# Softmax reciprocals of an attention kernel: from VectorE to GpSimd and ScalarE

**Profiler page.** One profiled execution on the slowest core, in us unless ns is written; L12 is line 12 of the kernel. 1 busy time (PEld: TensorE's weight loads), 2 busy tenths in 40 slices (PEclk: granted clock), 3 DMA queues, 4 the chain that ended last, 5 costly groups with the idle time before them and its releaser, 6 DMA issues.

```text
span 1479.1 us, 37124 instructions; the slowest of 8 cores (1464.9 to 1479.1 us)
## 1 busy us (share of the span) xinstructions
PE 1298.5 (88%) x14677; PEld 608.4 (41%) x14677; DVE 801.5 (54%) x1275; ACT 684.3 (46%) x705; POOL 36.7 (2%) x62
## 2 busy tenths in 40 slices
PE   3899999999999999899798787897897896977796
PEld 1444444444444446444344343343344342322232
DVE  5735546544211126655765665755756656566557
ACT  1322122121111100577577576676676675885550
POOL 1000000000000000000000000000000000000000
PEclk9999999999999999999899799898998998997998
DMA  9334143251333320000001000000000000045866
GB/s 252 93 58 100 29 101 93 37 86 22 67 90 93 93 64 15 16 3 17 2 2 31 2 2 17 2 2 17 2 2 16 2 17 2 2 76 145 159 181 184
DMA packets 31302, 81.17 MB, mean 55 GB/s; under 512 B 3744, under 2 KB 3872, under 8 KB 31008
## 3 DMA queue, kind: packets, MB, share of 16 engines
q1 hardware_dynamic: 23184, 50.37, 12.0%
q0 software_dynamic: 7520, 28.31, 11.5%
q10 hardware_dynamic: 432, 0.10, 0.0%
HBM read 90.31 MB, written 16.78 MB: 72 GB/s over the span
## 4 chain that ended last, share of the span: by engine, by line
PE 71%; DVE 16%; issue 8%; ACT 3%; DMA 1%; DVEq 0%; ACTq 0%; POOL 0%; SPq 0%; POOLq 0%
PE sc L552 15%; PE pf L599 9%; PE sc L576 8%; PE sc L643 7%; DVE rs L920 7%; PE av L663 6%; PE pf L607 6%; DVE rs L919 4%; PE av L552 4%; PE sm L552 4%; PE pf L629 4%; PE av L576 4%; PE sm L682 3%; ACT ex L752 2%; DVE kk L837 1%
## 5 line engine op out<-in xcount | busy, mean ns | idle before, releaser
L752 ACT ACTIVATE ex<-sc,bias 128x1024 bf16<-128x1024 f32 x544 | 575.1, 1111 | 320.1 <-PE sc L643 318.9
L663 PE MATMUL av<-ex,vv 128*32 128x512 bf16 (+3 forms) x2560 | 183.7, 368 | 65.4 <-DVE ex L893 61.5
L552 PE MATMUL sc<-xn,wgu 128*128 128x512 bf16 x1024 | 228.8, 381 | 6.8 <-ACT xn L715 4.0
L599 PE MATMUL pf<-xn,wqk_s 128*32 128x512 bf16 (+1 forms) x2736 | 207.7, 406 | 17.9 <-DVE kk L837 17.6
L643 PE MATMUL sc<-qq,kk 64*128 64x512 bf16 (+3 forms) x1280 | 194.6, 364 | 13.6 <-ACT ex L752 10.1
L552 PEld LDWEIGHTS sc<-xn,wgu 128*128 128x128 bf16 x1024 | 99.8, 98 | 126.2 <-issue 9.8
L607 PE MATMUL pf<-wv,xn 128*32 128x256 bf16 (+1 forms) x3200 | 129.2, 283 | 24.7 <-DVE vv L852 24.3
L643 PEld LDWEIGHTS sc<-qq,kk 64*128 64x128 bf16 x1280 | 56.3, 95 | 160.0 <-issue 153.6
L663 PEld LDWEIGHTS av<-ex,vv 128*32 128x32 bf16 x2560 | 68.9, 100 | 128.2 <-issue 92.8
L682 PE MATMUL sm<-ex,ones_s 128*32 128x512 bf16 (+3 forms) x1280 | 117.2, 369 | 0.1
L576 PE MATMUL sc<-h,wd 128*128 128x512 bf16 x528 | 115.8, 379 | 0.0
(11 more groups left out here) (86 smaller groups left out, 968.8 us busy)
## 6 DMA issues: line engine op xcount, KB each, us to landing
wgu<-wgu POOLq DMA_DIRECT2D x24, 512.0 KB, 5.2
xo<-x_own SPq DMA_DIRECT2D x16, 512.0 KB, 16.2
xr<-x_oth SPq DMA_DIRECT2D x16, 512.0 KB, 5.3
g_spill<-ag SPq DMA_DIRECT2D x32, 256.0 KB, 2.4
gs<-g_spill SPq DMA_DIRECT2D x32, 256.0 KB, 7.1
xs<-x_t SPq DMA_DIRECT2D x32, 256.0 KB, 8.1
out_t<-os SPq DMA_DIRECT2D x32, 256.0 KB, 4.9
wd<-wd POOLq DMA_DIRECT2D x8, 768.0 KB, 7.8
```

What stands on the lines that cost most here:

```text
L552: mm = tensor.matmul(dst, wgu[hc % 4][:, first + ec * 128:first + (ec + 1) * 128], xn_group(q)[:, ec, :], start=(ec == 0), stop=(ec == EC ...
L599: mm = tensor.matmul(dst[lane, :], wqk[:, at0 + lane.start:at0 + lane.stop], xn_group(g)[:, ec, :], start=(ec == 0), stop=(ec == EC - 1))
L663: mm = tensor.matmul(av[32 * t:32 * t + 32, q0:q0 + w], vv[p // 2 % 2][:, slot, p % 2 * 128 + 32 * t:p % 2 * 128 + 32 * t + 32], ex[k % 8] ...
L752: scalar.activation(ex[k % 8][:], sc[k % 2][:], AF.Exp, scale=SM, bias=bias[:, NJ * p + j:NJ * p + j + 1]).then_inc(exp_done, 1)
```

**Old kernel.**

| what | value |
|---|---|
| measured time, median of 3 | 1480.29 us (1479.92 to 1614.39) |
| the profiled execution: its own time | 1480.67 us |
| its span, slowest core (core 6) | 1479.1 us (cores 1464.9 to 1479.1) |
| granted TensorE clock, mean | 0.949 of full speed on core 6 |
| TensorE busy | 1298.5 us, 88% |
| VectorE busy | 801.5 us, 54% |
| ScalarE busy | 684.3 us, 46% |
| GpSimd busy | 36.7 us, 2% |
| chain that ended last | TensorE 71%, VectorE 16%, idle issue 8%, ScalarE 3% |

**Task.**

```python
xn = layernorm(x)
q, k = xn @ Wq + pos, xn @ Wk + pos        # per head, 64 lanes
v = xn @ Wv
attn = softmax(where(causal, q k^T / sqrt(1024), -max))
s = (attn @ v) @ Wo
g = silu((silu(xn @ wg^T) * (xn @ wu^T)) @ wd^T)   # hidden 3072
out = x + s * g
```

**Modification.** The sums are now copied out over all 128 partitions (each half of `sm` copied to the other half of `den`, then added), so that `den` holds every sum on the partitions where it is needed. For the first seven pairs GpSimd raises `den` to the power -1 in place, once a block. For the last pair ScalarE does it as Ln and then Exp with scale -1, between the exponentials of the steps. The product into `ao` follows four batches after the sums are out, where it was two before, and the output projections in the last pair start two batches later.

```diff
+SUMMED_IN = {}
...
+        SUMMED_IN[_group[-1] // 2 + 2] = block_of(_k)
...
-           range(END_B + 7, NBATCH), [END_B + 7, END_B + 13, END_B + 24])
+           range(END_B + 9, NBATCH), [END_B + 9, END_B + 15, END_B + 26])
...
+                def reciprocal(blk):                       # GpSimd
+                    d = den[blk % 2]
+                    gpsimd.wait_ge(sm_read, blk + 1)
+                    gpsimd.tensor_tensor(d[:], d[:], minus[:, 0:1].broadcast_to([128, 512]), ALU.pow
+                                         ).then_inc(rs_done, 1)
+
                 for p in range(1, NP):
...
+                    if p >= 2:
+                        reciprocal(NJ * (p - 2) + 3)
+                    for j in range(3):
+                        reciprocal(NJ * (p - 1) + j)
                 gpsimd.wait_ge(fill_full, kq_ready(NP - 1))
                 gpsimd.dma_start(out=wo, in_=wo_rows).then_inc(wo_landed, 16)
+                reciprocal(NJ * (NP - 2) + 3)
...
+                def log_sum(blk):                          # ScalarE
+                    d = den[blk % 2]
+                    scalar.wait_ge(sm_read, blk + 1)
+                    scalar.activation(d[:], d[:], AF.Ln).then_inc(ln_done, 1)
+
+                def reciprocal(blk):
+                    d = den[blk % 2]
+                    scalar.wait_ge(ln_done, blk - NJ * (NP - 1) + 1)
+                    scalar.activation(d[:], d[:], AF.Exp, scale=-1.0).then_inc(inv_done, 1)
...
+                    if k % 2 == 1:
+                        b = k // 2
+                        if SUMMED_IN.get(b - 1, -1) >= NJ * (NP - 1):
+                            log_sum(SUMMED_IN[b - 1])
+                        if SUMMED_IN.get(b - 2, -1) >= NJ * (NP - 1):
+                            reciprocal(SUMMED_IN[b - 2])
+                log_sum(NP * NJ - 1)
+                reciprocal(NP * NJ - 1)
...
                 def sums_out(k):                           # VectorE
...
-                        vector.wait_ge(rs_done, 2 * (blk - 1))
-                    vector.tensor_copy(d, sm[64:128, :]).then_inc(sm_copied, 1)
-                    vector.wait_ge(sm_copied, blk + 1)
-                    vector.tensor_tensor(d, sm[0:64, :], d, ALU.add).then_inc(sm_read, 1)
-
-                def reciprocals(blk):
-                    d = den[blk % 2][0:64, :]
-                    vector.wait_ge(sm_read, blk + 1)
-                    if blk >= 1:
-                        vector.wait_ge(ao_done, blk)
-                    vector.reciprocal(rs[0:64, :], d).then_inc(rs_done, 1)
-                    vector.reciprocal(rs[64:128, :], d).then_inc(rs_done, 1)
+                        vector.wait_ge(ao_done, blk - 1)
+                    vector.tensor_copy(d[0:64, :], sm[64:128, :]).then_inc(sm_copied, 1)
+                    vector.tensor_copy(d[64:128, :], sm[0:64, :]).then_inc(sm_copied, 1)
+                    vector.wait_ge(sm_copied, 2 * (blk + 1))
+                    vector.tensor_tensor(d[:], sm[:], d[:], ALU.add).then_inc(sm_read, 1)
...
-                    for blk in inverted:
-                        block_scaled(blk)
-                    for blk in summed:
-                        reciprocals(blk)
-                    summed, inverted = [], summed
+                    if b - 4 in SUMMED_IN:
+                        block_scaled(SUMMED_IN[b - 4])
```

More of the change, by code:

```diff
@@ L356, in build_program @@
     den = [at(f"den{i}", XR + 8192 + 2048 * i, [512], F32) for i in range(2)]
-    rs = at("rs", XR + 12288, [512], F32)
     sq = [at(f"sq{i}", a, [512]) for i, a in enumerate(
@@ L371, in build_program @@
     powers = at("powers", SMALL + 1152, [4], F32)
+    minus = at("minus", SMALL + 3424, [1], F32)
     norm = at("norm", SMALL + 1184, [4], F32)
@@ L429, in build_program @@
         sm_done, sm_copied, sm_read = sem("sm_done"), sem("sm_copied"), sem("sm_read")
-        av_read, rs_done, ao_done = sem("av_read"), sem("rs_done"), sem("ao_done")
+        inv_done = sem("inv_done")
+        av_read, ln_done, rs_done, ao_done = (sem("av_read"), sem("ln_done"), sem("rs_done"),
+                                              sem("ao_done"))
         g_landed, xt_landed = sems("g_landed", 8), sems("xt_landed", 8)
@@ L490, in _ @@
                 gpsimd.memset(powers[:], -0.5).then_inc(powers_set, 1)
-                gpsimd.wait_ge(powers_set, 1)
+                gpsimd.memset(minus[:], -1.0).then_inc(powers_set, 1)
+                gpsimd.wait_ge(powers_set, 2)
                 for n in range(4):
@@ L905, in sums_out @@
                     blk = block_of(k)
-                    d = den[blk % 2][0:64, :]
+                    d = den[blk % 2]
                     vector.wait_ge(sm_done, SUM_GROUP[k] + 1)
                     if blk >= 2:
-                        vector.wait_ge(rs_done, 2 * (blk - 1))
-                    vector.tensor_copy(d, sm[64:128, :]).then_inc(sm_copied, 1)
-                    vector.wait_ge(sm_copied, blk + 1)
-                    vector.tensor_tensor(d, sm[0:64, :], d, ALU.add).then_inc(sm_read, 1)
-                def reciprocals(blk):
-                    d = den[blk % 2][0:64, :]
-                    vector.wait_ge(sm_read, blk + 1)
-                    if blk >= 1:
-                        vector.wait_ge(ao_done, blk)
-                    vector.reciprocal(rs[0:64, :], d).then_inc(rs_done, 1)
-                    vector.reciprocal(rs[64:128, :], d).then_inc(rs_done, 1)
+                        vector.wait_ge(ao_done, blk - 1)
[3 more added lines that the diff above has]
+                    vector.tensor_tensor(d[:], sm[:], d[:], ALU.add).then_inc(sm_read, 1)
                 def block_scaled(blk):
                     p, j = blk // NJ, blk % NJ
-                    vector.wait_ge(rs_done, 2 * (blk + 1))
+                    if p < NP - 1:
+                        vector.wait_ge(rs_done, blk + 1)
+                    else:
+                        vector.wait_ge(inv_done, blk - NJ * (NP - 1) + 1)
                     vector.wait_ge(av_read, blk + 1)
-                    vector.tensor_tensor(ao[:, p, j * 512:(j + 1) * 512], un[blk % 2][:], rs[:], ALU.mult
+                    vector.tensor_tensor(ao[:, p, j * 512:(j + 1) * 512], un[blk % 2][:], den[blk % 2][:], ALU.mult
                                          ).then_inc(ao_done, 1)
@@ L931, in _ @@
                     fill(unit)
-                summed, inverted = [], []
                 for b in range(NBATCH):
@@ L951, in _ @@
                             sums_out(ks[-1])
-                            summed.append(block_of(ks[-1]))
                 for k in (NSTEP - 2, NSTEP - 1):
@@ L956, in _ @@
                 sums_out(NSTEP - 1)
-                reciprocals(NP * NJ - 1)
                 block_scaled(NP * NJ - 1)
```

**Outcome.** Slower: a run takes 128.9% more time than it did.

With the change the kernel takes 3388 us where it took 1480 us: 2.289 times as long, with a 95% interval of 2.283 to 2.296.

The account below looks back on a forecast made before the run. TensorE bounds the attention, but not alone: it waits mostly for VectorE, held up by reciprocals. 1480 us less 80 of waits plus 10 for ScalarE's last pair and contention gives 1410 us, range 1380 to 1510.

Parts of the forecast that it names:

- the price of the power: GpSimd's power over 512 columns in the attention: all hangs on it; under 12 us held likelier, 20 us the strongest way to slower.
- a power under 12 us: GpSimd's power over 512 columns, once a block: ends within the 12 us before the product follows; held for likelier.
- mostly fixed cost: Small GpSimd powers so far: 1033 ns over four columns and 922 ns over one, read as hardly growing with columns.
- 37 ns a column: GpSimd's power: slope (1033 - 922)/3 from the small powers, so 20 us for 512 columns in the strongest way to slower.
- the worst case in view: Attention, strongest way to slower: a power of 20 us makes VectorE stand still, about 1540 us; slower at all 0.20.
- The slower side: Attention: VectorE stands still at the product for a long power; about 1540 us, range to 1510 us, chance of slower 0.20.
- 12 us of slack: Between sums and product in the attention: four batches of 3.0 us each that the power may take.
- waits of 38 us a pair: VectorE at a power of 20 us: still about 8 us at three blocks, 13 us at the fourth, where it computed 27.
- the 70 us forecast: Whole kernel: gain from 1480 to 1410 us, as 80 us saved less 10 us of new costs.
- 80 us, of which 65 in the middle pairs: TensorE's waits on VectorE's reciprocals: some 65 of 78 us in six middle pairs, some 15 us in first, last and end.
- ScalarE's part for the last pair: Last pair: two small activations a block and perhaps two table loads of 1.28 us each, some 5 us as seen by TensorE.
- Contention between GpSimd and VectorE: Attention, after the change: contention takes a few us more, beside ScalarE's some 5 us.

**Why the prediction was wrong.**

**The main cause.** The change is slower by 1908 us (3388 for 1480) because GpSimd's power over 128x512 takes 81.95 us, and VectorE, which works in order, stands at the product that needs it for 73.8 us in each of 28 blocks; TensorE then runs out of masks and fill banks for 1992 us, where it had waited 103 us for them before, and is busy 24 us longer. With a multiply in the power's place, and nothing else different, the kernel (which then leaves out the normalisation in seven pairs) takes 1358.4 us, so the power accounts for all of the loss and for 2030 us against that run.

**The step that failed** was the price of the power. The prediction held a power under 12 us for likelier, because the small powers before took 1033 ns over four columns and 922 ns over one and were "mostly fixed cost". They say no such thing: 1033 ns is also what four columns at 159 ns (0.64 us) and 0.4 us of start give, the price that powers over 128 and over 512 columns showed. The mean of the one-column form hid what its single instances show, one of 582 ns and three of 1.03 to 1.04 us, so the difference of the two means was no slope: against the first of them (below: start and duration in us) it would have been (1033 - 582)/3 = 150 ns a column, against the others nothing, and no run shows why one form has two durations. The 37 ns a column, and the 20 us and 1540 us from it, were the worst case in view, and the range ended even below that, at 1510 us. From such rows only a bound can be had: if the price grows evenly with the columns, at most 1033/4 = 258 ns a column, which is 132 us for 512.

```profile
9.01 0.58 POOL L486 TENSOR_TENSOR rstd<-var,powers 128x1 f32<-128x1 f32 x1 [6.66 <-DVE var L772]
14.81 1.04 POOL L486 TENSOR_TENSOR rstd<-var,powers 128x1 f32<-128x1 f32 x1 [5.21 <-DVE var L772]
```

The slower side should have been open up to there, and the size of the work, 65,536 powers in one operation where the largest before had 512, should have been the first number of the sum.

**The mechanism of the slower side was right, its price and its slack were not.** The prediction said that VectorE stands still once the power outlasts the slack. It gave 12 us of slack, four batches of 3.0 us. But the sums come out at the end of a batch and the product stands early in the fourth batch after it, so three batches lie between, and before the stall at 622 us these took 2.3 to 2.9 us each. So VectorE had other work for 8 us only (81.95 - 73.8; with the power over 128 columns only, 20.75 - 362.6/28 = 7.8). For a power of 20 us it gave VectorE waits of 38 us a pair (its own terms, three of 8 and one of 13, make 37), 266 us in all, and 1540 us, which is 130 us above its time without such waits. With the power over 128 columns only, 20.75 us, VectorE waited 362.6 us and the kernel took 1679.0 us, 321 us above the one with the multiply: 262 us of it are TensorE's longer waits on VectorE, and 59 us are slower matmuls, a toll on the clock that was in no term of the sum.

**What the change would have gained was under-estimated.** Without a dear power it gains 122 us, not the 70 us forecast (1358.4 us with the multiply, for 1480.4). The windows of the attention stage, for the kernel before and for the one with the multiply (us, then busy time of TensorE, weight loads, VectorE, ScalarE, GpSimd, then clock):

```profile
610.00:1479.00 869.00, 719.52 (x11528) 326.61 (x11526) 543.00 (x831) 564.92 (x535) 4.67 (x8) 0.91 0.17 38
```

```profile
610.00:1355.00 745.00, 687.80 (x11626) 316.73 (x11622) 366.39 (x803) 574.52 (x548) 36.48 (x36) 0.98 0.18 44
```

TensorE's time without work falls from 149.5 to 57.2 us, by 92 us; its busy time for the same matmuls falls by 32 us, with the clock at 0.98 for 0.91. The first is what the prediction summed (80 us, of which 65 in the middle pairs); the second it left out. The same stage with the full power, one stall of that kernel by itself, and the stage with the power over 128 columns only:

```profile
610.00:3386.00 2776.00, 744.32 (x11560) 322.71 (x11554) 366.41 (x800) 572.09 (x545) 2299.53 (x36) 0.63 0.05 12
622.00:696.00 74.00, 1.09 (x20) 0.46 (x18) 0.00 (x0) 2.15 (x3) 74.00 (x1) 0.54 0.00 0
```

```profile
610.00:1674.00 1064.00, 746.36 (x11582) 324.58 (x11574) 354.77 (x802) 572.14 (x546) 585.89 (x36) 0.84 0.13 31
```

TensorE's busy time is 744.3 and 746.4 us: 57 and 59 us above the kernel with the multiply. So the clock's toll is the same for stalls of 13 us and of 74 us, some 2 us for each of the 28 (57/28). It is paid behind the stall: in the stall the granted clock is 0.54 on average, and in the first 5 us of matmuls after it 0.50, after which it is 1.00. The kernel with the short power shows the same (0.50 from 637.3 to 642.0 us, behind a stall of 13 us).

**What held.** TensorE is what bounds the attention, and what it waited for most was VectorE: with one reciprocal of 128x512 a block on VectorE in place of two of 64x512, the last pair on ScalarE and the power gone, the kernel took 1382.1 us. How much of that gain is the reciprocals and how much the later product isn't shown. ScalarE's part for the last pair costs next to nothing (8 operations of 0.63 us and one table load of 1.28 us), and against having it on VectorE it gains 7.4 us, near the resolution of the runs. Contention between GpSimd and VectorE, which the prediction put at a few us, is small at most: with the multiply VectorE's product stays within 678 to 693 ns, and the multiply itself within 1036 to 1353 ns. In the changed kernel some products take 1.40 us for 0.69 (one at 995.2 us, just as GpSimd begins the next power), some 4 us in all; no run tests the cause.

**What to carry to other kernels.**

The price of an operation on another engine is known only at the size at which it will run; the mean of a tiny one tells neither its slope nor its fixed part, and where the bound from such rows is wide, the range has to be as wide. An operation handed to a slower engine costs next to nothing as long as it ends before the in-order consumer comes to it: here that was 8 us, measured from the row of the last write to the row of the first use, and not from the count of batches in between; past it nearly every microsecond cost one of the kernel's, once a block. Before moving work away from an engine that blocks others, see whether the work is done twice there: one reciprocal over all 128 partitions for two over 64, with the rest of the change around it, gave 98 of the 122 us that an operation of 1.04 us on GpSimd gave.

**What the runs showed of the hardware.**

- A power (`pow`) on GpSimd costs 159 ns a column of 128 partitions in fp32, plus 0.3 to 0.4 us: 20.75 us over 128 columns, 81.95 us over 512. (Exponent -1, in place; whether the price depends on the exponent or the values was not tested, and three of the four powers over one column took 1.03 us, more than this line gives.) A multiply of the same form takes 1.04 us over 512, and VectorE's reciprocal 3.35 us.
- VectorE's reciprocal takes as long over 128 partitions as over 64 (3.35 us for 512 columns either way).
- The granted clock of TensorE is 0.54 on average within a stall of 74 us, and 0.50 (1.2 of 2.4 GHz) in the 5 us after it, where matmuls take nearly twice as long (1.90 us for 16, then 1.05 us). The cost is about 2 us a stall, for stalls of 13 us and of 74 us alike. In the kernel before, whose waits in the attention are at most 7.4 us each, the matmuls of the attention took 32 us longer than in the run with the multiply (clock 0.91 for 0.98).
